# Expert weights in six pieces, stores on SyncE, first rows turned ahead of the last shared sums, gate product ahead of weighting

### What does this kernel compute?

```python
scores = sigmoid(x @ gate_w.T) + bias
topk_w, topk_idx = top_k(scores, 4);  topk_w = topk_w / (sum(topk_w) + 1e-20)
cw = sum(one_hot(topk_idx, 16) * topk_w[..., None], axis=1)
g = einsum('th,eih->eti', x, Wg);  u = einsum('th,eih->eti', x, Wu)   # e=16, i=256, h=512
zw = silu(g) * u * cw.T[:, :, None]
out = einsum('eti,ehi->th', zw, Wd)
out = out + silu(x @ Sg.T) * (x @ Su.T) @ Sd.T                         # shared expert
x = x + out
```

### Which lines change?

`load_expert` loads an expert in six DMAs of 128 x 512 instead of one of 128 x 3072. SyncE issues the second expert's load right after the first two tiles' rows, without waiting for the first expert's. All eight stores of `xr` are on SyncE, behind both weight waits; before, ScalarE issued five of them. The shared sums of the last two blocks use banks 0 and 1, not 4 and 5; TensorE waits for all shared sums ahead of the first `down`, not ahead of the first `gate_up`. The turns of tiles 0 and 1 stand ahead of the additions of the last two shared sums on VectorE. In the loop, `mul` stands ahead of `y_copy`.

```diff
+PIECES = EW // D
+        def load_expert(sp, expert, at, landed):
+            for c in range(PIECES):
+                sp.dma_start(ering[:, bass.ds(at + c * D, D)],
+                             we_d[bass.ds(expert, 1), :, c * D:(c + 1) * D].rearrange("a p n -> (a p) n")).then_inc(landed, 16)
         def shared_down(j):
-            return ps[:, (6 if j < J - 2 else 4) + j % 2, :]
+            return ps[:, (6 if j < J - 2 else 0) + j % 2, :]
 # SyncE
             sp.wait_ge(s_o, NU)
+            first = sp.value_load(head[0:1, 0:1], min_val=0, max_val=E - 1)
+            load_expert(sp, first, 0, s_wdma[0])
             loads = sp.value_load(head[0:1, 2:3], min_val=TOPK, max_val=E)
-            first = sp.value_load(head[0:1, 0:1], min_val=0, max_val=E - 1)
-            sp.dma_start(ering[:, 0:EW], we_d[bass.ds(first, 1), :, :].rearrange("a p n -> (a p) n")).then_inc(s_wdma[0], 16)
+            second = sp.value_load(head[0:1, 1:2], min_val=0, max_val=E - 1)
...
                 load_block(sp, block_of, i, s_gx[i])
-            sp.wait_ge(s_wdma[0], 16)
-            sp.sem_inc(s_w, 1)
-            second = sp.value_load(head[0:1, 1:2], min_val=0, max_val=E - 1)
-            sp.dma_start(ering[:, EW:2 * EW], we_d[bass.ds(second, 1), :, :].rearrange("a p n -> (a p) n")).then_inc(s_wdma[1], 16)
-            sp.wait_ge(s_wdma[1], 16)
-            sp.sem_inc(s_w, 1)
-            for j in range(J - 3, J):
+            load_expert(sp, second, EW, s_wdma[1])
+            for i in range(2):
+                sp.wait_ge(s_wdma[i], 16 * PIECES)
+                sp.sem_inc(s_w, 1)
+            for j in range(J):
                 sp.wait_ge(s_x4, j + 1)
                 sp.dma_start(out_d[j * P:(j + 1) * P, :], xr[:, j, :]).then_inc(s_out, 16)
...
                 sp.wait_ge(s_ed, free + 1)
-                sp.dma_start(ering[:, bass.ds(at, EW)],
-                             we_d[bass.ds(expert, 1), :, :].rearrange("a p n -> (a p) n")).then_inc(s_wdma[1], 16)
-                sp.wait_ge(s_wdma[1], 16 * o)
+                load_expert(sp, expert, at, s_wdma[1])
+                sp.wait_ge(s_wdma[1], 16 * PIECES * o)
 # ScalarE
-            def out_rows(j):
-                act.wait_ge(s_x4, j + 1)
-                act.dma_start(out_d[j * P:(j + 1) * P, :], xr[:, j, :]).then_inc(s_out, 16)
-                elif kind == "sh_d" and step[1] >= 3:
-                    out_rows(step[1] - 3)
 # VectorE
                 elif kind == "sh_d":
                     j = step[1]
+                    if j >= J - 2:
+                        turn(j - (J - 2), j % 2)
                     dve.wait_ge(s_hd, j + 1)
...
-            turn(0, 0)
-            turn(1, 1)
...
             turn(4, 0)
+            mul(3, 1)
             y_copy(1, 1)
-            mul(3, 1)
             with dve.Fori(4, tail + 2, 2) as n:
                 for i, par in ((n, 0), (n + 1, 1)):
                     turn(i + 1, 1 - par)
+                    mul(i, par)
                     y_copy(i - 2, par)
-                    mul(i, par)
             turn(tail + 3, 1)
-            for i in range(2):
-                y_copy(tail + i, i)
-                mul(tail + 2 + i, i)
+            mul(tail + 2, 0)
+            y_copy(tail, 0)
+            y_copy(tail + 1, 1)
+            mul(tail + 3, 1)
 # TensorE
                     if 2 <= j < J - 2:
                         pe.wait_ge(s_x4, j - 1)
+                    if j == J - 2:
+                        pe.wait_ge(s_trc, len(TRN))
...
-            pe.wait_ge(s_trc, len(TRN))
-            pe.wait_ge(s_x4, J)
             pe.sem_inc(s_ed, 1)
             gate_up(0, 0, *first)
...
             act_in(1, 1, 0)
+            pe.wait_ge(s_x4, J)
             down(0, 0, 0, old)
```

More of the change, by code:

```diff
@@ L852, in route_columns, with turn @@
                 chosen(cols[:, 5:6], ordx, ALU.is_equal, part4, eu).then_inc(s_tabc, 1)
+            def turn(i, par):
+                dve.wait_ge(s_gx[par], i * 32 + (64 if par == 0 else 32))
+                if not isinstance(i, int) or i >= 2:
+                    dve.wait_ge(s_eg, i - 1)
+                dve.transpose(xT[:, par, :].rearrange("p (k a j) -> p a k j", k=KC, a=4),
+                              xrow[:, par, :].rearrange("p (a k i) -> p a k i", a=4, k=KC)).then_inc(s_txc, 1)
             def stat(col, src):
@@ L1021, in _ @@
                     dve.tensor_tensor(xr[:, j, :], shared_down(j), xr[:, j, :], ALU.add).then_inc(s_x4, 1)
[L1023 to L1029, removed]
             def mul(i, par):
```

### Where does the old version spend its time?

How to read it: one execution, slowest core, us unless ns; L and a number is a source line. 1 busy time by engine, 2 the same in 40 slices (tenths; PEclk the granted TensorE clock), 3 DMA queues, 4 the chain that set the end, 5 groups by cost and what they waited for, 6 DMA issues and landing times.

```text
span 733.5 us, 9514 instructions
## 1 busy us (share of the span) xinstructions
PE 686.8 (94%) x2428; PEld 393.0 (54%) x2429; DVE 340.8 (46%) x831; ACT 199.6 (27%) x562; POOL 175.3 (24%) x226
## 2 busy tenths in 40 slices
PE   6999899989999899999999999996898999999992
PEld 3555344435678777777776565543333444444440
DVE  4898333441013756567575577463123333333321
ACT  4443332324224433324332242221011111111110
POOL 2244210100000000040422405263024332233332
PEclk9999999999999999999999999999999999999997
DMA  9999995021000000010113102037776767866643
GB/s 338 412 420 420 422 422 218 0 107 66 1 1 0 1 1 1 1 58 1 57 46 100 57 1 116 0 130 195 246 234 101 190 103 179 235 118 109 102 57 43
DMA packets 47569, 97.39 MB, mean 133 GB/s; under 512 B 5760, under 2 KB 27008, under 8 KB 45856
## 3 DMA queue, kind: packets, MB, share of 16 engines
q1 hardware_dynamic: 17072, 66.13, 24.0%
q0 software_dynamic: 8816, 18.00, 12.7%
q10 hardware_dynamic: 21648, 12.85, 6.0%
HBM read 42.93 MB, written 54.17 MB: 132 GB/s over the span
## 4 chain that ended last, share of the span: by engine, by line
PE 36%; DMA 4%; issue 3%; DVE 3%; ACT 1%; SPq 1%; POOL 1%; another core or an unknown queue 1%; ACTq 0%; POOLq 0%; DVEq 0%
PE ps L1094 28%; PE ps L1249 4%; DMA out<-rq,sidx 2%; PE ps L1085 2%; DMA kv<-in_experts 1%; PE ps L1237 1%; DVE r L959 1%; PE ps L1221 1%; ACT r L675 1%; SPq L389 1%; POOL slot_rows L530 0%; DVE smx L941 0%; DVE r L957 0%; ACTq L389 0%
## 5 line engine op out<-in xcount | busy, mean ns | idle before, releaser
L1094 PE MATMUL ps<-kv,rq 128*128 x432 | 196.1, 602 | 5.9 <-SPq L459 3.0
L1094 PEld LDWEIGHTS ps<-kv,rq 128*128 128x128 f32 x432 | 79.8, 193 | 95.8 <-issue 95.3
L1094 PE MATMUL ps<-zT,r 128*128 128x256 f32 (+1 forms) x400 | 92.9, 388 | 1.5 <-ACT kv L637 0.9
L1249 PE MATMUL ps<-r 128*128 128x512 f32 x192 | 85.1, 593 | 0.0
L560 POOL DMA_INDIRECT out<-rq,sidx x36 | 56.7, 1574 | 115.8 <-DMA out<-rq,sidx 94.6
L1094 PEld LDWEIGHTS ps<-zT,r 128*128 128x128 f32 x400 | 75.0, 190 | 15.6 <-issue 5.0
L675 ACT ACTIVATE r<-ps,snm 128x128 f32<-128x128 f32 x128 | 45.3, 366 | 105.7 <-DVE snm L943 105.7
L530 POOL DMA_INDIRECT slot_rows<-zrow,sloti x32 | 32.5, 1016 | 115.5 <-DVE sloti L1005 107.9
L491 POOL TENSOR_SCALAR ve<-mv 128x1 f32<-128x1 f32 x32 | 7.3, 228 | 220.6 <-DVE mv L856 220.5
L1249 PEld LDWEIGHTS ps<-r 128*128 128x128 f32 x192 | 35.2, 190 | 38.3 <-issue 38.3
L1033 DVE TENSOR_TENSOR rq<-ps,rq 128x256 f32<-128x256 f32 x36 | 15.2, 423 | 82.9 <-ACT rq L730 79.8
(11 more groups left out here) (163 smaller groups left out, 892.3 us busy)
## 6 DMA issues: line engine op xcount, KB each, us to landing
slot_rows<-rq SPq DMA_DIRECT2D x4, 8192.0 KB, 49.7
kv<-in_experts SPq DMA_DIRECT2D x9, 1536.0 KB, 7.5
rq<-slot_rows ACTq DMA_DIRECT2D x136, 64.0 KB
r<-in_Wq SPq DMA_DIRECT2D x1, 3072.0 KB, 21.4
r<-in_Wo SPq DMA_DIRECT2D x1, 3072.0 KB, 10.4
r<-in_ctx SPq DMA_DIRECT2D x8, 256.0 KB, 8.5
xr<-in_x SPq DMA_DIRECT2D x8, 256.0 KB, 8.4
r<-in_shared SPq DMA_DIRECT2D x1, 1536.0 KB
```

What stands on the lines that cost most here:

```text
L1094: mm = pe.matmul(out, lhs(k), rhs(k), start=(k == 0), stop=(k == n - 1))
L1249: mm = pe.matmul(ps[:, 7, :], oT[:, j % 2, m, :], wo[:, m, :], start=(m == 0), stop=(m == NQT - 1))
```

### How fast was the old version?

| | before |
|---|---|
| runs, us | 734.27, 731.38, 733.59; median 733.59 |
| profiled execution, us | 735.28, span 733.5 |
| mean granted clock | 0.987 |
| TensorE busy | 686.8 us (94%) |
| VectorE busy | 340.8 us (46%) |
| ScalarE busy | 199.6 us (27%) |
| GpSimd busy | 175.3 us (24%) |
| HBM | 42.93 MB read, 54.17 MB written |

### What was predicted before the run?

TensorE was taken to bound the expert stage, so only its waits could be won: 733.6 - 1.7 (start) - 5.1 (gate product ahead of the weighting) = 726.8 us, stated as 727.0. The range was 721.5 to 731.5.

### Did it help?

About level: a run takes 0.4% less time than it did.

| | before | changed |
|---|---|---|
| median, us | 732.8 (20 runs) | 729.38 (20 runs, 726.89 to 733.95) |
| ratio to before | | 0.996, 95% interval 0.9942 to 0.9978 |
| profiled execution, us | 735.28, span 733.5 | 727.16, span 725.4 |
| mean granted clock of that execution | 0.987 | 0.990 |
| TensorE busy, us | 686.8 | 683.5 |

The kernel is 0.4% faster; the medians lie 3.4 us apart. The two profiled executions lie 8.1 us apart, since the one of before was among its slower ones and the one after among its fastest. A difference read between them has to be held against the medians.

What follows compares the result with a forecast made beforehand.

Steps and rivals of the forecast that it cites:

- TensorE sets the time of the expert stage, and only its waits can be won: Expert stage, 513 us to the end: tiles nearly gapless at 0.22 + 5.15 us; waits of 1.94, 2.98 and 3.58 us.
- The clock's part: Matmuls behind TensorE's 3.58 us wait for a gate product: 6.64 us where 5.15 is usual, 1.5 us to be won.
- The gate product ahead of the weighting wins 5.1 us, since TensorE gets one more tile ahead of the late scatter: VectorE's order in the tile loop: one more tile, about 5.4 us, covers the 3.58 us wait and 1.5 us behind it.
- The start wins 1.7 us, by weights that land sooner: Second expert's load: SyncE starts it some 0.7 us earlier, no stores beside it, weights landing 1.7 us sooner.
- The turns let the first tile start at about 511.3 us, 1.9 us sooner, and the wait for the weights takes it back: First expert's start: turns ahead of the last sums; the 1.94 us is not gained, as the second tile awaits weights.
- The stores no longer run beside the load, which helps it: Second expert's load: without stores beside it, despite six issues costing SyncE more, part of a landing 1.7 us sooner.
- After the wait for the second weights the matmuls stay slow: Second expert's first matmuls: idle time ahead stays about 3 us and the slow matmuls behind it stay, so no gain.
- The strongest way to the other side: eight stores delay the third expert's load by 5 us: Third expert's load: landing 5 us later, with later scatters holding TensorE, gives 736 us; slower by over 0.5%: 0.06.

### Why was the prediction right in time and wrong in its largest term?

The forecast was 727.0 us in a range of 721.5 to 731.5, from 733.6; measured were 729.38 us against 732.8, ratio 0.996 (0.9942 to 0.9978). The time lies in the range, but the gain is half of the 6.8 us that the sum gave, and it fell within 0.5%, which had a chance of 0.20. That the time fits is in part luck: one term of the sum was far too large, and the loads brought more than their term. **The main cause of the gain is the loads: with six DMAs per expert and the second expert's load issued without a wait, and nothing else changed, the kernel took 728.53 us, ratio 0.9944 (0.9928 to 0.9961), about 4.1 us.** With all of the change but the six pieces, one DMA per expert, it was 0.9987 (0.9968 to 1.0007), with the six pieces and nothing else 0.9985 (0.9961 to 1.0009). Times "behind the tables" below are counted from the twelve small matmuls that order the tables of tiles, just ahead of the expert stage.

- *TensorE sets the time of the expert stage, and only its waits can be won.* Right: tiles take 0.22 + 5.15 us in every profile, and the bytes are the same. The clock's part was taken as sure, 1.5 us behind the long wait; it differs in each execution.
- *The gate product ahead of the weighting wins 5.1 us, since TensorE gets one more tile ahead of the late scatter.* This is the step that failed. Alone it gave 0.9978 (0.9963 to 0.9993), about 1.6 us; in the changed kernel its removal moved the ratio from 0.996 to 0.9967, which the intervals do not tell apart. The reason is in GpSimd's scatters into the output. They follow one another, and the first three took 24.5 us with the product alone moved, against 16.1 us of tiles: a lag of 8.4 us, more than the 5.4 us of slack. The wait moved from the gate product to a down product that needed the weighting's bank, and to the gate product of the next tile: 1.07 + 1.42 + 0.26 + 0.18 us and 0.25 us ahead of them, 3.2 us in all, where 3.9 us had stood. The prediction saw that the bank is wanted two tiles on, and did not add the scatters up over three tiles. It also missed a path to the next product: the turn stands behind the late weighting on VectorE, ScalarE's four row loads (1.8 us) wait for the turn, and the silu that the product needs stands behind them. In the changed kernel this path ends in a wait of 1.33 us, behind one of 1.42 us for the bank.
- *The start wins 1.7 us, by weights that land sooner.* About right in size for the start, but it was not all that the loads brought. The second load was forecast to be issued 0.7 us earlier. It came 6.75 us behind the tables, where the kernel with only the gate product moved, which has not the odd 3.76 us wait of the kernel before, has 9.2 us: 2.4 us. One part, 1.0 us, is the wait and register load that no longer stand between the row loads and it; the other is that the eight row loads were issued in 4.44 us instead of 6.32 us. The load itself did not become shorter: from its first issue to its use it took 9.7 us in the changed kernel, 9.2 us with the product alone moved. So the second expert's matmuls came 16.5 us behind the tables, against 18.4 us: 1.9 us sooner. Yet the loads alone won 4.1 us, in a kernel whose profile had those matmuls at 20.0 us. The term left out what the loads do behind the start. It was not foreseen that they move the chain of scatters: the fourth came 51.3 us behind the tables, against 56.8 us with the product alone moved, and 54.2 us with the loads alone.
- *The turns let the first tile start at about 511.3 us, 1.9 us sooner, and the wait for the weights takes it back.* Right in that nothing is left of it: with the turns put back the ratio was 0.9954 (0.9935 to 0.9973), and TensorE still waited 2.77 us for the second weights. But the first tile started only 1.0 us sooner than with the turns put back (10.0 against 10.9 us behind the tables). What released it was SyncE, which signals the first expert's weights only when its six issues for the second, 3.03 us, are done.
- *The stores no longer run beside the load, which helps it.* Not borne out: with five of the eight stores on ScalarE again the ratio was 0.9940 (0.9918 to 0.9961), and the wait for the second weights 2.69 us against 2.80 us. Whether the stores on SyncE cost something is open, since the intervals overlap; but the two kernels with both load edits and five stores on ScalarE have lower ratios (0.9940, 0.9944) than the three with all stores on SyncE (0.9954 to 0.9967). The Trainium skill, "DMA: Bandwidth & Descriptors", section "Issuing engines are not separate DMA queues", has it that issuing from several engines only saves sequencer time, as all transfers share the same 16 DMA engines. The trace agrees in that TensorE's wait for the weights is the same either way. The sequencer time is seen too: eight stores hold SyncE for 5.38 us, three for 1.34 us.
- *After the wait for the second weights the matmuls stay slow.* It depended on the execution. In the changed kernel they took 3.69 us after a wait of 2.80 us, before 5.12 us after one of 2.98 us.
- *The strongest way to the other side: eight stores delay the third expert's load by 5 us.* The delay came nearly in full: the third load was issued 8.5 us behind the second expert's matmuls, against 4.0 us before. The earlier start hid it (523.62 us, before 523.91), and no tile waited for it.

The profile before misled in one more way. It held a wait of 3.76 us of ScalarE for the tables, and behind it 3.72 us of TensorE, that the eight other profiles do not have. Of the 8.1 us between the two profiled spans, 6.3 lie between the tables' matmuls and the second expert's, and more than half of those are this wait; 4.3 lie behind the second expert's matmuls, and elsewhere the kernel before was 2.5 us ahead.

What stays open: how the loads' gain is split between the start and the later tiles. In the profile with the loads alone the second tile was late (20.0 us) and the time was still the whole gain's. Nor was the early issue tried alone: the kernel with it and one DMA per expert also had the other edits, of which the stores on SyncE may cost something. And why six DMAs let other transfers through is argued, not shown. The Trainium skill, the same page, section "Queues, rings and completion order", says that a DMA engine takes turns between rings and drains a whole packet before it switches; that smaller pieces then hold others up for less is an inference. The runs fit it in that SyncE waited 5.1 and 1.6 us for GpSimd's scatters of the normed rows in two kernels with one DMA, and 0.2 us or less in the six kernels with six. They do not prove it: the kernel before, with one DMA, shows no such wait behind its 4.4 us for the tables, and no run changed the size of the pieces apart from the number of DMAs.

### What carries over to other kernels?

Where buffers are freed by transfers that follow one another, add up their spacing over as many of them as the buffers reach, and compare it with the pace of the engine that waits; an order that lends one step of slack only moves a lag of one and a half. Follow the engine queues too: an instruction that moves ahead of a late one still meets it again through whatever stands behind the late one, here a turn, the row loads that wait for it, and the silu behind those. Look at what the issuing queue of a large prefetch waits for beside it, and at what it signals only after it. And take the size of a stall from more than one execution before it enters a sum.

### What did the runs show of the hardware?

TensorE's granted clock fell to the lower level in several places that differ from one execution to the next. In the nine profiles, from the tables' matmuls on, it fell after TensorE's waits of 3.72, 2.98 and 3.58 us in the kernel before, of 6.08 us with one DMA per expert, of 8.08 and 2.82 us with the pieces alone, and of 3.70 us with both load edits. After shorter waits it sometimes fell and sometimes not: it did after 1.92, 1.97, 2.21 and 2.42 us in four places, and did not after 1.94 (twice), 2.01, 2.69, 2.77 and 2.80 us in six others. In the kernel with both load edits alone, the granted clock was 1.00 for the 20 us up to the wait of 1.92 us, and 0.50 from 555 to 557 us, behind it. At the second expert eight matmuls took 5.29 us after the wait of 2.21 us, and 3.69 us after the one of 2.80 us. A fall cost 1.4 to 2.8 us in the rows seen.

How much of the gain is clock can only be bounded. The span times the missing share of the mean clock is an estimate of the time lost to it, from above, since a low clock costs nothing while TensorE waits. Within one session, each of the four kernels with both load edits that were run as experiments lost 1.2 to 1.9 us less in this way than the kernel before, of a gain of 2.3 to 4.9 us between mean spans. For the loads alone it was 9.0 against 10.2 us, of a gain of 4.3 us. So the clock carries a part of the gain and not all of it.
